# Attention substeps with z ahead of the scores, an unsplit third-norm transpose, and values scaled one substep later

**Profiler page.** One profiled execution on the slowest core, in us unless ns is written; L12 is line 12 of the kernel. 1 busy time (PEld: TensorE's weight loads), 2 busy tenths in 40 slices (PEclk: granted clock), 3 DMA queues, 4 the chain that ended last, 5 costly groups with the idle time before them and its releaser, 6 DMA issues. The chain is left out here.

```text
span 1133.4 us, 25832 instructions
## 1 busy us (share of the span) xinstructions
PE 1025.6 (90%) x7658; PEld 923.5 (81%) x7659; DVE 656.9 (58%) x1819; ACT 578.5 (51%) x2016; POOL 292.2 (26%) x571
## 2 busy tenths in 40 slices
PE   3788999982899999859999999999999999859998
PEld 2556998872899999858888888889888888649997
DVE  3422688863411111147777777777777777576765
ACT  1210233321344433227777777777777777655552
POOL 7702457652700000035722122222212211010000
PEclk9885999975999999969999999999999999969999
DMA  4644700006211111001200000000000000000001
GB/s 119 189 145 143 243 8 25 21 32 189 59 39 42 40 40 42 25 14 43 54 4 3 0 0 0 0 0 0 0 0 0 0 0 1 1 0 23 28 25 39
DMA packets 33142, 46.37 MB, mean 41 GB/s; under 512 B 4911, under 2 KB 27914, under 8 KB 32318
## 3 DMA queue, kind: packets, MB, share of 16 engines
q1 hardware_dynamic: 22286, 32.01, 9.3%
q0 software_dynamic: 4608, 9.44, 3.0%
q10 hardware_dynamic: 6192, 4.23, 1.1%
HBM read 27.83 MB, written 14.75 MB: 38 GB/s over the span
## 5 line engine op out<-in xcount | busy, mean ns | idle before, releaser
L1164 ACT ACTIVATE wz_a<-bank,attend_free 128x128 f32<-128x128 f32 x512 | 181.4, 367 | 121.4 <-DVE attend_free L1210 119.8
L1091 PE MATMUL bank<-tokens_turned,wz_high_and_b 128*128 128x256 f32 x384 | 108.3, 282 | 0.7 <-ACT tokens_turned L1182 0.7
L1093 PE MATMUL bank<-tokens_turned,wz_low 128*128 128x256 f32 x384 | 108.8, 283 | 0.0
L1092 PE MATMUL bank<-tokens_turned,wz_high_and_b 128*128 128x256 f32 x384 | 108.2, 282 | 0.0
L1094 PE MATMUL bank<-tokens_turned,wz_high_and_b 128*128 128x256 f32 x384 | 108.0, 281 | 0.0
L1095 PE MATMUL bank<-tokens_turned,wz_high_and_b 128*128 128x256 f32 x384 | 107.4, 280 | 0.0
L1164 ACT ACTIVATION_READ_ACCUMULATOR wz_a<-bank,attend_free 128x1 f32 x512 | 104.2, 204 | 0.0
L1038 POOL TENSOR_TENSOR attend_free<-attend_free,keep 128x1 f32<-128x1 f32 x64 | 12.2, 190 | 349.8 <-DVE attend_free L1292 349.8
L867 PE MATMUL bank<-turned 128*128 128x128 f32 x468 | 93.5, 282 | 6.2 <-issue 4.1
L897 ACT ACTIVATE turned<-bank 128x384 f32<-128x384 f32 x78 | 37.2, 490 | 119.0 <-PE bank L868 95.3
L1244 DVE TENSOR_TENSOR z<-bank,z 64x512 fp32r<-64x512 f32 x64 | 43.8, 684 | 90.7 <-ACT z L1177 90.7
(11 more groups left out here) (292 smaller groups left out, 2949.1 us busy)
## 6 DMA issues: line engine op xcount, KB each, us to landing
wide<-in_w_e SPq DMA_DIRECT2D x4, 1152.0 KB
sorted_x<-wide SPq DMA_DIRECT2D x1, 3744.0 KB, 14.7
turned<-sorted_x SPq DMA_DIRECT2D x39, 96.0 KB, 1.9
sorted_y<-turned ACTq DMA_DIRECT2D x39, 96.0 KB, 1.6
wide<-in_w_e SPq DMA_DIRECT2D x4, 768.0 KB
out<-forward_free SPq DMA_DIRECT2D x32, 96.0 KB, 1.6
keep<-rows SPq DMA_DIRECT2D x8, 378.0 KB
wz_a<-in_wz SPq DMA_DIRECT2D x1, 1632.0 KB, 7.3
```

Of the source, the lines that this page charges most:

```text
L1091: pe.matmul(o, wz[:, 0, m], src[:, AH, :], start=True, stop=False)
L1092: pe.matmul(o, wz[:, 0, m], src[:, AL, :], start=False, stop=False)
L1093: pe.matmul(o, wz_low[:, m], src[:, AH, :], start=False, stop=False)
L1164: ins = act.activation(probs[:, par, a, :], bank[i][:, S * p:S * (p + 1)], ACT.Exp, bias=neg[:, par, a:a + 1], accum_out=sums[:, par, a:a ...
```

**Starting point.**

- median of 3 runs: 1134.2 us (1133.01 to 1135.09)
- the profiled execution: its own time, its span: 1135.28 us, 1133.4 us
- mean granted TensorE clock of it: 0.94
- busy: TensorE, VectorE, ScalarE, GpSimd: 1025.6, 656.9, 578.5, 292.2 us
- exponentials (line 1164), activations and accumulator reads: 181.4 and 104.2 us, 512 of each
- ScalarE's wait for the maxima (line 1210), 500 to 1000 us: 119.8 us in 64 waits, the longest 2.4 us
- the fourth norm's two copies on ScalarE (lines 1188, 1189): 0.31 and 0.28 us

**Task.**

```python
def _L1_attn_ref(e_s, Wqk, Wvk):          # e_s: layer norm of h, (32, 128, 192)
    qe = jnp.einsum('bsd,hed->bhse', e_s, Wqk)
    scores = jnp.einsum('bqd,bhkd->bhqk', e_s, qe)
    ak = jax.nn.softmax(scores, axis=2)    # over the queries q
    ws = jnp.einsum('bhqk,bkd->bhqd', ak, e_s)
    hk = jnp.einsum('bhqd,hod->bhqo', ws, Wvk)
    Bq, Hh, Q, O = hk.shape
    return jnp.transpose(hk, (0, 2, 1, 3)).reshape(Bq, Q, Hh * O)
h = h + _L1_attn_ref(_layernorm(h), Wqk, Wvk)
```

**Change tried.** On TensorE, each substep now takes the transposes first, then z for the next half, then the scores. On ScalarE the bank 6 copies come first, then the three z casts, then the copy of the products (now of substep n - 2), then all eight exponentials. On VectorE the scaling of the values moves to the substep behind (n - 1), and the maxima stand behind the z subtractions. The third norm is no longer split by GpSimd: TensorE turns it whole (two transposes instead of four), ScalarE writes the high part from PSUM and VectorE the low part. Moved blocks are cut.

```diff
         @block.gpsimd
-                q, r = seq_ahead(g, c, 1)
-                if q is not None:
-                    pool.wait_ge(ln3[4], q + 1)
-                    wait(pool, t3_in, q - 1)
-                    pool.sem_inc(k.paced)
-                    pool.tensor_copy(e3s[:, r % 2, 0, :].bitcast(F32R), e3[:, r % 2, :]).then_inc(split, 1)
-                    pool.wait_ge(split, 2 * q + 1)
-                    pool.tensor_tensor(e3s[:, r % 2, 1, :], e3[:, r % 2, :], e3s[:, r % 2, 0, :], ALU.subtract
-                                       ).then_inc(split, 1)
         @block.tensor
-                if on(n):
-                    e, zz = et[:, slot], z[half]
...
+                q, r = seq_ahead(g, c, 2)
+                if q is not None:
+                    pe.wait_ge(ln3[4], q + 1)
+                    wait(pe, t3_out, q)
+                    wait(pe, t4_out, 2 * seqs_until(g, c - 6))
+                    for i in range(2):
+                        mm = pe.transpose(bank[6][:, S * i:S * (i + 1)], e3[:, r % 2, P * i:P * (i + 1)], k.ident)
+                    mm.then_inc(t3_in, 1)
+                q, r = seq_behind(g, c, 4)
...
                 if on(n, -HG, N - HG):
                     src = et[:, (slot + half) % 2]
...
-                q, r = seq_ahead(g, c, 2)
-                if q is not None:
-                    pe.wait_ge(split, 2 * q + 2)
...
-                    for i in range(4):
-                        mm = pe.transpose(bank[6][:, S * i:S * (i + 1)],
-                                          e3s[:, r % 2, i // 2, P * (i % 2):P * (i % 2) + P], k.ident)
-                    mm.then_inc(t3_in, 1)
-                q, r = seq_behind(g, c, 4)
...
+                if on(n):
+                    e, zz = et[:, slot], z[half]
...
         @block.scalar
-                for i in (0, 2, 1, 3, 4):
-                    if i in (0, 1):
-                        if on(n):
...
-                    elif on(n, -HG, N - HG):
-                        i = {2: 2, 3: 0, 4: 1}[i]
+                q, r = seq_ahead(g, c, 2)
+                if q is not None:
+                    act.wait_ge(t3_in, q + 1)
+                    wait(act, s_in[1], n - j)
+                    act.copy(et[:, r // HG, AH:BH + 1, S * j:S * (j + 1)],
+                             bank[6][:, 0:2 * S].rearrange("p (a b) -> p a b", a=2)).then_inc(t3_high, 1)
+                q, r = seq_behind(g, c, 4)
...
+                for i in (2, 0, 1):
+                    if on(n, -HG, N - HG):
                         zz, two = z[1 - half], slice(2 * j, 2 * j + 2)
                         act.wait_ge(z_in[i], n + HG + 1)
...
-                if on(n - 1):
-                    act.wait_ge(pv_in, n)
-                    wait(act, back_in, n - 2)
-                    act.copy(ot[:, 1 - par, :, :], bank[7][:, 0:2 * P].rearrange("p (a b) -> p a b", a=2)
+                if on(n - 2):
+                    act.wait_ge(pv_in, n - 1)
+                    wait(act, back_in, n - 3)
+                    act.copy(ot[:, par, :, :], bank[7][:, 0:2 * P].rearrange("p (a b) -> p a b", a=2)
                              ).then_inc(ot_out, 1)
+                if on(n):
+                    for i in range(2):
+                        act.wait_ge(maxed[i], n + 1)
+                        wait(act, pv_in, n - 1)
+                        for p in range(HP):
...
         @block.vector
-                if on(n):
-                    for odd in range(2):
-                        dve.wait_ge(s_in[odd], n + 1)
-                        dve.tensor_reduce(neg[:, par, HP * odd:HP * (odd + 1)],
...
+                if on(n - 1):
+                    was = c - 1
+                    for odd in range(2):
+                        dve.wait_ge(exped[odd], n)
+                    dve.reciprocal(rec[:, 1 - par, :], sums[:, 1 - par, :]).then_inc(recip, 1)
+                    dve.wait_ge(recip, n)
...
+                    dve.tensor_tensor(vz[:, 1 - par, :, 0:HO].rearrange("p (a b) o -> p a b o", a=2),
...
+                q, r = seq_ahead(g, c, 2)
+                if q is not None:
+                    dve.wait_ge(t3_high, q + 1)
+                    dve.tensor_tensor(et[:, r // HG, AL:BL + 1, S * j:S * (j + 1)],
+                                      bank[6][:, 0:2 * S].rearrange("p (a b) -> p a b", a=2),
+                                      et[:, r // HG, AH:BH + 1, S * j:S * (j + 1)], ALU.subtract
+                                      ).then_inc(t3_out, 1)
                 for i in (2, 0, 1):
                     if on(n, -HG, N - HG):
...
-                    if i == 2 and on(n):
-                        for odd in range(2):
-                            dve.wait_ge(exped[odd], n + 1)
-                        dve.reciprocal(rec[:, par, :], sums[:, par, :]).then_inc(recip, 1)
                 if qa is not None:
                     dve.wait_ge(hy, qa + 1)
                     dve.sem_inc(k.paced)
                     dve.bn_stats(st[:, 0, ra, :], H[:, qa, :]).then_inc(ln3[0], 1)
                 if on(n):
-                    q = 4 * g + HG * (c // 4) + j
...
+                    for odd in range(2):
+                        dve.wait_ge(s_in[odd], n + 1)
+                        dve.tensor_reduce(neg[:, par, HP * odd:HP * (odd + 1)],
...
```

More of the change, by code:

```diff
@@ L955, in attend @@
     ot = w.take(2, 2, P)
-    e3, e3s = w.take(2, 2 * P), w.take(2, 2, 2 * P)
+    e3 = w.take(2, 2 * P)
     e4, e4t = w.take(2, D), w.take(2, 2, S)
@@ L970, in attend @@
     ln4 = [sem("d4_" + n) for n in ("stats", "aggr", "eps", "rstd", "normed")]
-    split, t3_in, t3_out, vk_in, vk_out = (sem("d_" + n) for n in ("split", "t3_in", "t3_out", "vk_in", "vk_out"))
+    t3_in, t3_high, t3_out, vk_in, vk_out = (sem("d_" + n) for n in ("t3_in", "t3_high", "t3_out", "vk_in", "vk_out"))
     z_in = [sem(f"z_in{c}") for c in range(3)]
@@ L1067, in _ @@
                 cols = slice(S * j, S * (j + 1))
-                if on(n):
-                    e, zz = et[:, slot], z[half]
-                    for odd in range(2):
[L1071 to L1081, removed]
+                q, r = seq_ahead(g, c, 2)
[8 more added lines that the diff above has]
+                if q is not None:
+                    pe.wait_ge(ln4[4], q + 1)
+                    wait(pe, t4_out, 2 * q)
+                    wait(pe, t3_out, seqs_until(g, c + 4))
+                    pe.transpose(bank[6][:, 0:S], e4[:, r % 2, 0:DA], k.ident)
+                    pe.transpose(bank[6][0:DB, S:2 * S], e4[:, r % 2, DA:D], k.ident).then_inc(t4_in, 1)
                 if on(n, -HG, N - HG):
@@ L1096, in _ @@
                         mm.then_inc(z_in[i], 1)
-                q, r = seq_ahead(g, c, 2)
-                if q is not None:
-                    pe.wait_ge(split, 2 * q + 2)
-                    wait(pe, t3_out, q)
-                    wait(pe, t4_out, 2 * seqs_until(g, c - 6))
-                    for i in range(4):
-                        mm = pe.transpose(bank[6][:, S * i:S * (i + 1)],
-                                          e3s[:, r % 2, i // 2, P * (i % 2):P * (i % 2) + P], k.ident)
-                    mm.then_inc(t3_in, 1)
-                q, r = seq_behind(g, c, 4)
[L1107 to L1112, removed]
+                if on(n):
+                    e, zz = et[:, slot], z[half]
+                    for odd in range(2):
+                        o = bank[odd][:, :].rearrange("p (a b) -> p a b", a=HP)
+                        high, low, b = (zz[:, i, odd, :, cols] for i in range(3))
+                        wait(pe, exped[odd], n)
+                        pe.wait_ge(high_out[odd], n - j + HG)
+                        pe.matmul(o, e[:, AH, cols], high, start=True, stop=False)
+                        pe.matmul(o, e[:, AL, cols], high, start=False, stop=False)
+                        pe.wait_ge(z_out[2], n - j + HG)
+                        pe.matmul(o, e[:, BH, cols], b, start=False, stop=False)
+                        pe.matmul(o, e[:, BL, cols], b, start=False, stop=False)
+                        pe.wait_ge(z_out[odd], n - j + HG)
+                        pe.matmul(o, e[:, AH, cols], low, start=False, stop=True).then_inc(s_in[odd], 1)
                 if on(n - 1):
@@ L1155, in _ @@
                 par = c % 2
-                for i in (0, 2, 1, 3, 4):
-                    if i in (0, 1):
-                        if on(n):
[L1160 to L1166, removed]
-                    elif on(n, -HG, N - HG):
-                        i = {2: 2, 3: 0, 4: 1}[i]
+                q, r = seq_ahead(g, c, 2)
[5 more added lines that the diff above has]
+                q, r = seq_behind(g, c, 4)
+                if q is not None:
+                    act.wait_ge(t4_in, q + 1)
+                    wait(act, e4_kept, 2 * q)
+                    act.copy(e4t[:, r % 2, 0, :], bank[6][:, 0:S]).then_inc(t4_out, 1)
+                    act.copy(e4t[0:DB, r % 2, 1, :], bank[6][0:DB, S:2 * S]).then_inc(t4_out, 1)
+                for i in (2, 0, 1):
```

(45 more changed lines are left out.)

**Effect.** New time over old: 1.0065, so slower.

The changed kernel takes 1142.36 us (median of 7 runs, 1138.5 to 1145.52) against 1134.2 us before: a ratio of 1.0065, 95% interval 1.0043 to 1.0087. It is slower by about 8 us, where 41 us had been forecast. The profiled execution took 1138.5 us, its span is 1136.7 us and its mean granted clock 0.941.

The account below looks back on a forecast made before the run. TensorE was taken to pace attention before at 7.5 us a substep, a serial ScalarE and VectorE chain of mean 8.1 us after. The sum, 0.65 us times 62 substeps, added 40 us: 1175 us, range 1155 to 1195.

Parts of the forecast that it names:

- That the change adds a cycle of ScalarE and VectorE, in this order of operations: Attention substep: exponentials stand behind all z casts, maxima behind all four z subtractions, so the chain between exponentials is serial.
- That the cycle takes 8.1 us: Attention substep after the change: 7.84 us with the third norm's copy, 8.36 in the others, mean 8.1.
- That a substep before takes 7.5 us: Attention stage before: 860 matmuls in 100 us on TensorE, 64.5 a substep on average, so 7.5 us.
- The prediction's own sum: Attention stage: 0.65 us times 62 substeps with z, 40 us, giving 1175 us.
- That TensorE sets the pace before: Attention stage before: TensorE is busy for a whole 100 us stretch, while ScalarE and VectorE have a quarter free.
- the up to 10 us that the transposes were to give: TensorE in attention: two of four transposes go for each of 32 sequences, at most 0.3 us each, 10 us.
- That TensorE now waits before the scores: Attention substep after the change: TensorE needs about 7.3 us, less than the chain, so it waits before the scores.
- That the norms' scaling right behind bn_aggr hides under the exponentials: VectorE meets each norm's scaling right behind bn_aggr, with GpSimd's two steps between; that should hide under the exponentials.
- The strongest way to the other side: ScalarE and VectorE chain stays under TensorE's 7.5 us, transposes and some gaps come off: 1124 us; chance of faster 0.10.

**Why the forecast had the right sign and five times the size.**

The main cause: in the changed order a substep is as long as one serial chain of ScalarE and VectorE. Eight exponentials, a copy out of PSUM bank 6 (a turned norm), two z casts, four z subtractions, in half the substeps bn_stats (the third norm's statistics), a maximum, and then the next exponentials. A subtraction needs its cast and an exponential its maximum; but the copies and casts stand behind the exponentials, and the maxima behind the subtractions, only by the order in which the two engines take their work: the maxima waited for the scores twice, for 1.7 us in all. The chain takes 7.60 us in two and 7.92 us in two of every four substeps, 7.76 on average, against 7.63 us for a substep before. Times 62 substeps that is 8 us, the measured loss; the first and last substeps are of other lengths, and in the one pair of traces the attention stage differs by 6.2 us. With nothing but the two maxima moved ahead of the last two z subtractions and bn_stats, the changed kernel took 1127.7 us (0.7% under the kernel before); with nothing but bn_stats moved behind the maxima it took 1134.7 us, the time before.

- **That the change adds a cycle of ScalarE and VectorE, in this order of operations:** right. The pieces of the trace add up to the period without a remainder.
- **That the cycle takes 8.1 us:** this is the larger failed step, too long by 0.34 us. The terms were durations of records, and records of one engine overlap. The fourth norm's two copies, counted as 0.59 us, hold ScalarE for 0.30 from the first one's start to the next operation's; the third norm's, counted as 0.43, for 0.25; bn_stats, counted as 0.36, holds VectorE for 0.27; four subtractions, counted as 2.72, for 2.63. The terms that had been read from start to start, the exponentials (2.78) and the casts (1.22), measured 2.77 and 1.25. The Trainium skill, page "ScalarE: Activation LUTs", section "What ACT_TABLE_LOAD costs", says that back-to-back ACTIVATEs overlap by about 93 ns. Here each exponential is an activation and a read of its accumulator, and the read begins 0.10 us before the activation's record ends (0.37 us from 710.54, the read at 710.81), close to that; the fourth norm's copies overlap what follows them by 0.12 to 0.16 us, more than that.
- **That a substep before takes 7.5 us:** this is the other failed step, 0.13 us a substep. It was worked out from 860 matmul records in 100 us and the program's 64.5 matmuls a substep, but the trace holds more than one record for some matmuls: 527 in the eight substeps from 607.00 to 668.05, 65.9 each. The eight starts of the exponentials in this stretch give 7.63 directly. With both steps the difference of the two periods, 8.1 less 7.5, shrinks from 0.60 us to 0.13. The prediction's own sum went on with 0.65 where these two figures give 0.60; that is 3 of its 40 us.
- **That TensorE sets the pace before:** wrong. Its busy time filled the stretch, but the ends of its matmuls are modelled and overlap, so short waits vanish in it. VectorE's maxima hardly waited for it (1.3 us in four waits of 128). A period before, 7.77 us from 637.60, is the sum of a chain of ScalarE and VectorE without a gap: two times four exponentials with two z casts between them, a third z cast, two subtractions, VectorE's small operations, a maximum. With two transposes for each sequence taken off TensorE in the old order, and a low part put on VectorE that delays what stands behind it by 0.33 us, the kernel got slower, 1143.2 us; the substeps with a low part grew by 0.32 or 0.33 us, and the others did not get shorter. So the up to 10 us that the transposes were to give were not there to be had. The Trainium skill, page "Perfetto Trace Analysis", section "Identifying the Most-Contended Engine", says that the busy share of matmuls is no good measure of how close a kernel is to its roofline. This trace fits that: a busy share of 100% stood beside a chain on other engines that set the period.
- **That TensorE now waits before the scores:** it waited, but before the products (its weight loads 57 times, for 35.8 us), and hardly before the scores (4.5 us in four waits).
- **That the norms' scaling right behind bn_aggr hides under the exponentials:** right. VectorE waits about 29 us for GpSimd at each of the two norms between 500 and 1000 us, and in the three substeps from 702 to 726 us still stands idle for 0.42 to 0.81 us at the z casts, so the wait delays nothing in the chain.
- **The strongest way to the other side, that the chain overlaps more than seen and the time falls to 1124 us:** it named the right doubt, but it needed the chain to fall below the old period. The chain stayed 0.13 us above it.

The unsplit norm cuts both ways. In the old order it cost 8 us, since its low part lay in the old chain. In the new order it gains: with the split put back, early in GpSimd's substep, the kernel took 1148.0 us, since ScalarE's copy of 512 columns then holds it for 0.47 us instead of 0.25 in half the substeps.

**What to carry to other kernels.**

Before you price a reordering, measure the period of the loop from one repeated operation's starts, and write the chain that closes on itself across iterations, engine order included, in start-to-start distances; a sum of durations is too long. If a chain of two in-order engines sets the period, move what is not needed next behind what the other engine waits for: here two maxima placed ahead of two subtractions and bn_stats were worth 1.3%. A full busy line of TensorE isn't proof that it sets the pace; look for who waits for it.

**What the runs showed of the hardware.**

The chain repeats very exactly: four substeps took 31.03 us from 601.93 and again from 632.96 (to 663.99), so terms of 0.03 us can be read from it. And a stall at the head of TensorE's substep costs more than itself: with the split kept behind GpSimd's norm steps, 95 us of recorded waits came with a granted clock of 0.88 where it had been 1.00, and the kernel was 149 us slower. In the profile TensorE's busy time rose from 1025.6 to 1083.8 us for the same 7658 matmul records, so the loss is idle time and slower matmuls together.
